# A transformer layer on one core: attention b's norm pair by pair, its projection and the second FFN in one program

## The chip, the cores and the metric

One core of a Trainium2 chip runs the whole kernel. The metric is the device time of one execution in microseconds. The engines are TensorE (PE in the profile; PEld is its weight load), VectorE (DVE), ScalarE (ACT), GpSimd (POOL) and SyncE (SP, which here only issues DMAs). Each runs its own queue in order; semaphores tie them.

## The reference

1024 tokens x of 256 columns go through attention a, an FFN, attention b and the same FFN again, each added to x. Cut to the two parts that the change touches (the names are the reference's):

```python
q = concat([cp @ W_qc, rope(cp @ W_qr)]); k = concat([c @ W_kc, rope(x @ W_kr)]); v = c @ W_v   # 16 heads
probs = softmax(where(causal, q @ k.T / sqrt(192), -inf))
attn = probs @ v + io                      # io: one row for all tokens, from a small sparse branch
x = x + attn.reshape(s, 16 * 128) @ W_o

def bitlinear(x, w):                       # in the FFN: fc (256 to 1024), gelu, proj (1024 to 256)
    xn = layer_norm(x); x_hat = absmax_quant(xn)    # a clip at the row's largest absolute value
    return x_hat @ ternarize(w).T
x = x + bitlinear(gelu(bitlinear(layernorm(x), w_fc)), w_proj)
```

## The kernel before

Tokens lie on 128 partitions in NT = 8 tiles of P = 128. `k.ps` are the 8 PSUM banks of 512 columns. Products that need full precision are made of a high and a low part: ScalarE copies (`hi`, rounded), VectorE or GpSimd subtracts (`lo`), and TensorE multiplies hi by hi, lo by hi and hi by lo.

`attention` (L106) runs attention b for 8 pairs of heads. A pair has 16 steps (`PER`): tile of queries `qt` 0 to 7, two heads each; a step's keys go up to its own tile, so steps get longer (about 1 to 3 us). In step i TensorE makes the scores, then turns the probabilities of step i - 2 (L188), then the values of a finished tile (L201); VectorE takes the maximum (L226) and copies odd turns and the output `k.oT` out of PSUM; ScalarE does the exp with its sum into `k.den` (L252) and the even turns (L244). `QueriesB` (L1650) is the work beside it, placed by step numbers: four query products of the next pair at `HALF_AT` (L1689, into bank 7), ScalarE's copy `raw`, GpSimd's cosine, sine and sum (L1718, L1725, L1760), a DMA swap of halves from SyncE, and the splits `hi` (L1775) and `lo` (L1783) at `SPLIT_AT` = 12 and 15. The output is not yet divided by the sums.

`finish_attention` (L988), a program of its own (each `nc.Block` begins when all engines have ended the one before), does that. VectorE takes the reciprocals of all 8 x 16 sums and splits each in three bf16 parts (L1095 to L1102); TensorE turns them (L1040), ScalarE copies them, and a product with a 0/1 matrix `sel` spreads a head's reciprocal over its 64 partitions (L1018, 512 tokens and a pair at a time); VectorE multiplies (L1082); ScalarE and VectorE or GpSimd split the result (L1063, L1008). W_o is split by ScalarE (L1054) and VectorE (L1104), the row `io @ W_o` is added to x by GpSimd (L1069). Then `project(t)` (L1031) does 24 matmuls a tile, and `add` (L1090) adds to x and takes the statistics. The second half of the tokens is normalised between the first tiles.

`ffn` (L1125), again a program, goes over the 8 tiles: VectorE or GpSimd centre and clip x (`x_all` L1262 to L1265; L1247, L1250), TensorE turns it (L1159), ScalarE and VectorE split it (L1206, L1282), TensorE makes the hidden product `fc` (L1169). ScalarE does Gelu with its sum (L1223), centring (L1230) and squares (L1240), VectorE the maximum and clip (L1275 to L1277), TensorE turns it and makes the output product `proj` (L1180). `ffn_norm` (L1116) makes the scale of all tiles in twelve small steps on VectorE; the last one is L1122. It is called once, when all statistics are there. At the end VectorE scales and adds (L1308), and SyncE stores.

Of the kernel before, what the change touches and what calls it, by code (L numbers as in the profile page):

```python
# [987 lines left out]
def finish_attention(nc, ctx, k, name, ng, sel, row=None):  # L988

    s = Stage(ctx, nc, name)
    parts = [(half, g) for half in range(2) for g in range(ng)]

    def of(n):
        half, g = parts[n]
        return g, slice(half * BANK, (half + 1) * BANK)

    def parts_before(t):

        return range(ng + 2 * t, ng + 2 * t + 2) if 2 * t < ng else ()
    def lo(eng, n, sem):

        g, sl = of(n)
        eng.wait_ge(s("o_hi"), n + 1)
        eng.tensor_tensor(k.o_lo(g, sl), k.oT[:, g, sl], k.o_hi[:, g, sl].bitcast(F32), ALU.subtract).then_inc(s(sem), 1)  # L1008

    with nc.Block() as block:  # L1010

        @block.tensor
        def _(pe):
            def spread_product(n):
                g, sl = of(n)
                if n >= 4:
                    pe.wait_ge(s("o_norm"), n - 3)
                pe.matmul(k.ps[:, n % 4, :], sel[:, g, :], k.rT[:, sl], start=True, stop=True).then_inc(s("spread"), 1)  # L1018

            def project(t):  # L1020
                done = ng if t < 4 else 2 * ng
                pe.wait_ge(s("o_hi"), done)
                pe.wait_ge(s("o_lo_even"), done // 2)
                pe.wait_ge(s("o_lo_odd"), done // 2)
                if t >= 2:
                    pe.wait_ge(s("x_new"), t - 1)
                tokens = slice(t * P, (t + 1) * P)
                for g in range(ng):
                    hi, lo = k.o_hi[:, g, tokens], k.o_lo(g, tokens)
                    for m, (o, w) in enumerate(((hi, k.wo_hi), (lo, k.wo_hi), (hi, k.wo_lo))):  # L1030
                        ins = pe.matmul(k.ps[:, 4 + t % 2, 0:D], o, w[:, g, :],  # L1031
                                        start=(g == 0 and m == 0), stop=(g == ng - 1 and m == 2))
                ins.then_inc(s("proj"), 1)

            if row is not None:
                pe.matmul(k.ps[:, 7, 0:D], k.ones[:, :], row, start=True, stop=True).then_inc(s("row"), 1)
            pe.wait_ge(s("parts"), 1)
            turned = k.ps[0:96, 6, :].bitcast(BF16)
            for t in range(NT):
                ins = pe.transpose(turned[:, t * P:(t + 1) * P], k.r3[:, t, :], k.ident_bf[:, :])  # L1040
            ins.then_inc(s("rT"), 1)
            pe.wait_ge(s("rT_out"), 1)
            for n in range(ng):
                spread_product(n)
            pe.wait_ge(s("w_hi"), 1)
            pe.wait_ge(s("w_lo"), 1)
            for t in range(NT):
                for n in parts_before(t):
                    spread_product(n)
                project(t)  # L1050

        @block.scalar
        def _(act):
            act.activation(k.wo_hi[:, :, :], k.w_out[:, :, :], ACT.Copy).then_inc(s("w_hi"), 1)  # L1054
            if row is not None:
                act.wait_ge(s("row"), 1)
                act.activation(k.row_all[:, :], k.ps[:, 7, 0:D], ACT.Copy).then_inc(s("row_out"), 1)
            act.wait_ge(s("rT"), 1)
            act.activation(k.rT[:, :], k.ps[0:96, 6, :].bitcast(BF16), ACT.Copy).then_inc(s("rT_out"), 1)
            for n in range(len(parts)):  # L1060
                g, sl = of(n)
                act.wait_ge(s("o_norm"), n + 1)
                act.activation(k.o_hi[:, g, sl], k.oT[:, g, sl], ACT.Copy).then_inc(s("o_hi"), 1)  # L1063

        @block.gpsimd
        def _(pool):
            if row is not None:
                pool.wait_ge(s("row_out"), 1)
                pool.tensor_tensor(k.x[:, :, :], k.x[:, :, :], k.row_all[:, :].unsqueeze(1).broadcast_to([P, NT, D]),  # L1069
                                   ALU.add).then_inc(s("x_row"), 1)  # L1070
            for n in range(0, len(parts), 2):
                lo(pool, n, "o_lo_even")

        @block.vector
        def _(dve):
            c = Chain(dve, s("dve"))

            def normalise(n):
                g, sl = of(n)
                o = k.oT[:, g, sl]  # L1080
                dve.wait_ge(s("spread"), n + 1)
                dve.tensor_tensor(o, k.ps[:, n % 4, :], o, ALU.mult).then_inc(s("o_norm"), 1)  # L1082
                if n >= 2 and n % 2 == 0:
                    lo(dve, n - 1, "o_lo_odd")
                if n == len(parts) - 1:
                    lo(dve, n, "o_lo_odd")
# [22 lines left out]
            for t in range(NT):  # L1109
                for n in parts_before(t):  # L1110
                    normalise(n)
                add(t)

def ffn_norm(dve, c, k):  # L1116


# [943 lines left out]
```

## Time and profile before

| | us |
|---|---|
| median of 3 runs (lowest, highest) | 745.59 (745.36, 746.0) |
| profiled execution, its own time | 743.69 |
| its span, first to last instruction | 742.0 |
| TensorE busy, share of the span | 652.8, 88% |
| VectorE, ScalarE, GpSimd busy | 467.6, 413.6, 174.9 |
| mean granted clock of TensorE | 0.953 |
| attention b, first score to the end of the last copy | 314.9 to 628.1 |
| projection program | 628.4 to 676.4 |
| second FFN | 676.9 to 742.0 |

The profile's timeline has a line for a run of like instructions of an engine: start and length in us, source line, output<-input, shapes, count, and in brackets how long the engine had stood idle before and what ended that. Windows give the busy time of each engine in a stretch, with the number of instructions in parentheses; PEclk is the granted clock as a share of 2.4 GHz, 0.50 being 1.2 GHz. Matmuls are pipelined, so a group's length has the end of its last one in it; the distance between two starts is the better measure.

### The profile page before, as it was taken

Reading aid. Unit: us, or ns where it says so; the run is one execution under the profiler, and the core shown is the slowest. Engines: PE = TensorE matmul, PEld = TensorE weight load, DVE = VectorE, ACT = ScalarE, POOL = GpSimd, SP = SyncE. Lnnn points to the kernel's source line nnn. Section 1 sums busy time; section 2 is a strip of 40 time slices with the busy share of each in tenths; the row PEclk is TensorE's granted clock in tenths of the full one; section 3 lists DMA queues with packets and bytes.
Section 4 is the critical chain, followed back from the end, with each engine's and each line's share of the span. In section 5 each row is a group of like instructions: output and inputs, shape, how many; then the busy total and the mean of one; then the engine's idle time right before and its main releaser. Section 6 shows DMA issues by size and latency. Waiting matters only on the chain. (4 is left out here: it accounts for less than half of the span.)

```text
span 742.0 us, 13246 instructions
## 1 busy us (share of the span) xinstructions
PE 652.8 (88%) x4948; PEld 472.0 (64%) x4948; DVE 467.6 (63%) x906; ACT 413.6 (56%) x862; POOL 174.9 (24%) x158
## 2 busy tenths in 40 slices
PE   3999889998689789799999999999999998496886
PEld 2655433334467747467777777777777776285775
DVE  5676889893865764736454545545554655865666
ACT  1557767785278631356565656565565555321794
POOL 4001211121133000043342525251525100622200
PEclk9999999999979999989999999999999999598898
DMA  3000110000290020100000000010101000000001
GB/s 127 1 2 2 59 59 2 3 2 1 53 364 19 0 75 15 29 15 15 15 16 15 16 8 22 1 30 1 30 1 23 8 1 1 1 1 0 1 1 57
DMA packets 11936, 20.33 MB, mean 27 GB/s; under 512 B 2689, under 2 KB 9089, under 8 KB 11745
## 3 DMA queue, kind: packets, MB, share of 16 engines
q1 hardware_dynamic: 11456, 18.64, 8.5%
q8 instruction: 40, 0.66, 0.3%
q10 hardware_dynamic: 416, 0.85, 0.3%
q14 instruction: 24, 0.19, 0.1%
HBM read 13.85 MB, written 1.05 MB: 20 GB/s over the span
## 5 line engine op out<-in xcount | busy, mean ns | idle before, releaser
L226 DVE TENSOR_REDUCE nmax<-banks 128x1 f32<-128x256 f32 (+7 forms) x128 | 96.7, 755 | 114.3 <-PE banks L179 113.8
L177 PE MATMUL banks<-k_hl,q_hl 128*128 128x512 f32 (+3 forms) x576 | 135.3, 362 | 8.0 <-DVE q_hl L1751 5.1
L252 ACT ACTIVATE prob_b<-banks,nmax 128x256 f32<-128x256 f32 (+7 forms) x128 | 94.8, 740 | 49.3 <-DVE nmax L226 47.7
L177 PEld LDWEIGHTS banks<-k_hl,q_hl 128*128 128x128 f32 x576 | 96.9, 191 | 30.8 <-issue 9.6
L758 DVE TENSOR_REDUCE nmp<-banks 128x2 f32<-128x1024 f32 (+3 forms) x96 | 87.7, 953 | 16.0 <-PE banks L647 12.0
L244 ACT ACTIVATE pT_b<-banks 128x512 f32<-128x512 f32 (+2 forms) x96 | 52.0, 542 | 81.1 <-PE banks L188 79.8
L188 PE MATMUL banks<-ident,prob_b 128*128 128x128 f32 x576 | 86.4, 276 | 1.6 <-DVE pT_b L229 1.3
L1718 POOL TENSOR_TENSOR qs<-xn,cos 128x512 f32<-128x512 f32 x28 | 35.8, 1278 | 185.9 <-ACT xn L1697 185.7
L201 PE MATMUL banks<-pT_b,c_tok 128*64 128x128 f32 x1152 | 77.0, 278 | 0.6 <-DVE oT_b L234 0.5
L854 ACT ACTIVATE pT_a<-banks 128x512 f32<-128x512 f32 (+3 forms) x136 | 58.5, 483 | 26.1 <-PE banks L671 25.4
L201 PEld LDWEIGHTS banks<-pT_b,c_tok 128*64 128x64 f32 x1152 | 61.6, 136 | 11.1 <-issue 10.1
L188 PEld LDWEIGHTS banks<-ident,prob_b 128*128 128x128 f32 x576 | 61.8, 141 | 3.7 <-DVE pT_b L229 1.8
L552 POOL TENSOR_SCALAR_AFFINE_SELECT pT_a<-pT_a 128x512 f32<-128x512 f32 x32 | 22.5, 707 | 145.0 <-ACT pT_a L854 122.9
L229 DVE COPY pT_b<-banks 128x128 f32<-128x128 f32 (+3 forms) x96 | 46.3, 482 | 5.4 <-PE banks L188 4.7
L671 PE MATMUL banks<-qT,kT 64*128 64x512 f32 (+3 forms) x192 | 39.9, 420 | 8.5 <-ACT pT_a L854 3.4
L1169 PE MATMUL banks<-t_fc,xqT 128*128 128x512 f32 x128 | 39.6, 460 | 5.2 <-DVE xqT L1282 5.1
L671 PEld LDWEIGHTS banks<-qT,kT 64*128 64x128 f32 x192 | 18.5, 184 | 38.2 <-ACT pT_a L854 15.8
L685 PE MATMUL banks<-pT_a,v_a 128*32 128x512 f32 (+3 forms) x384 | 40.1, 497 | 0.8 <-ACT pT_a L854 0.4
L640 PE MATMUL banks<-kT,qT 64*128 64x512 f32 (+3 forms) x192 | 37.8, 403 | 2.8 <-DVE nmp L758 1.9
L1180 PE MATMUL banks<-t_pr,hT 128*128 128x256 f32 x256 | 38.3, 308 | 1.1 <-ACT qs L1211 0.6
L1760 POOL TENSOR_TENSOR qs<-qs 64x1024 f32<-64x1024 f32 x14 | 33.2, 2373 | 23.9 <-issue 23.4
L1180 PEld LDWEIGHTS banks<-t_pr,hT 128*128 128x128 f32 x256 | 35.6, 213 | 1.6 <-issue 1.5
(258 smaller groups left out, 1156.3 us busy)
## 6 DMA issues: line engine op xcount, KB each, us to landing
qs<-xn SPq DMA_DIRECT2D x28, 128.0 KB, 2.3
wT<-in_w_heads_turned SPq DMA_DIRECT2D x1, 3072.0 KB, 12.4
w_ob<-in_L_attn_b_W_o SPq DMA_DIRECT2D x1, 2048.0 KB, 17.8
xn<-in_w_fc_turned SPq DMA_DIRECT2D x1, 1024.0 KB, 4.9
tok<-in_w_proj_turned SPq DMA_DIRECT2D x1, 1024.0 KB, 8.8
w_idx<-in_L_attn_b_W_idx SPq DMA_DIRECT2D x1, 1024.0 KB, 4.9
out<-x SPq DMA_DIRECT2D x8, 128.0 KB, 1.8
w_qkv<-in_L_attn_a_Wqkv ACTq DMA_DIRECT2D x1, 768.0 KB, 5.5
```

What stands on the lines that cost most here:

```text
L177: ins = pe.matmul(out, q, kk[:, c0:c0 + n], start=(m == 0), stop=(m == len(ps) - 1 and not last))
L188: ins = pe.transpose(k.ps[:, 4 + n % 2, (b % 4) * P:(b % 4 + 1) * P], probs_of(i2, b * P, (b + 1) * P), k.ident[:, :])
L201: ins = pe.matmul(k.ps[width * jj:width * (jj + 1), 6, 0:P], value(b, g * hu + jj), k.pT[:, u % 2, jj, b * P:(b + 1) * P], start=(b == 0), ...
L226: dve.tensor_reduce(k.nmax[:, qt_of[i], units[u][0] * hu + j:units[u][0] * hu + j + 1], scores_of(i), AX.X, ALU.max, negate=True).then_inc ...
L229: take_out(dve, i2, 1, lambda o, a: dve.tensor_copy(o, a).then_inc(s("out_odd"), 1))
L244: take_out(act, i2, 0, lambda o, a: act.activation(o, a, ACT.Copy).then_inc(s("out_even"), 1))
L252: act.activation(probs_of(i, 0, nk), scores_of(i), ACT.Exp, bias=k.nmax[:, qt_of[i], h:h + 1], accum_out=k.den[:, qt_of[i], h:h + 1]).then ...
L671: pe.matmul(exp_bank(i, j)[:, 0:BANK - q0], k.kT[r, 2 * g + p, kt * P:(kt + 1) * P], k.qT[r, 2 * g + p, half * BANK + q0:(half + 1) * BANK ...
L685: ins = pe.matmul(summed()[32 * j:32 * j + 32, q0:BANK], k.v_a[:, kt, 4 * g + j, :], k.pT[:, i % w.SLOTS, j, 0:BANK - q0], start=(kt == 0) ...
L758: dve.tensor_reduce(k.nmp[:, u % 2, ch, qt % 4, 2 * p:2 * p + 2], max_banks(i)[:, :, 0:n], AX.X, ALU.max, negate=True).then_inc(s("max"), 1)
L854: act.activation(out[:, j, :], exp_bank(i, j)[:, 0:BANK - q0], ACT.Exp).then_inc(s("exp"), 1)
L1180: ins = pe.matmul(k.ps[:, 7, 0:D], k.hT[:, t % 2, part, f, :], k.t_pr[:, f, :], start=(f == 0 and part == 0), stop=(f == FO - 1 and part = ...
```

## The change

The reciprocals of pair g are made, turned, spread and multiplied in pair g + 1, at four steps (`NORM_AT`, in the last pair `NORM_AT_LAST`), through bank 7, which the query products use as well; these move to steps 1, 3, 5, 7. The row is added to x at the beginning of attention b, W_o is split in its last pair, and the output of tiles 0 and 1 without the last pair of heads is split there as well. `finish_attention` and the call of `ffn` go; `project_and_ffn` has both in one program. It projects tiles 0 to 2 in the order of what is ready, then 3 and 4, and puts tiles 5, 6 and 7 between the first FFN tiles. `ffn_norm` is called for tiles 0 to 2, then for 3 to 7. The buffers of `q_hl`, `aw1`, `cp1`, `k_hi` and others are used again, so that nothing has to be allocated between the programs. The FFN's own steps are the old ones.

```diff
-    HALF_AT = (0, 3, 6, 9)
+    HALF_AT = (1, 3, 5, 7)
+    NORM_AT = (3, 9, 11, 13)
+    NORM_AT_LAST = (4, 6, 8, 10)
@@ def product(self, pe, m):
+        if m == 4:
+            pe.wait_ge(s("row_out"), 1)
+        if m >= 8 and m % 4 == 0:
+            pe.wait_ge(s("n_mult"), 2 * (m // 4 - 2))
+    def parts(self, dve, c, g):
+        dve.wait_ge(s("exp"), self.PER * (g + 1))
+        if g >= 1:
+            dve.wait_ge(s("n_turned"), g)
+        c.step(dve.reciprocal(k.rden[:, :, :], k.den[:, :, 2 * g:2 * g + 2]))
...
+    def turn_parts(self, pe, g):
+        pe.wait_ge(s("q_raw"), 4 * min(g + 2, self.pairs - 1))
...
+        pe.wait_ge(s("n_parts"), g + 1)
+        turned = k.ps[0:6, 7, :].bitcast(BF16)
+        for t in range(NT):
+            ins = pe.transpose(turned[:, t * P:(t + 1) * P], k.r3[:, t, :], k.ident_bf[:, :])
...
+    def spread(self, pe, g, half, bank):
+        pe.wait_ge(s("n_rT"), g + 1)
...
+        pe.matmul(k.ps[:, bank, :], k.sel_bf[:, :], k.rT[:, half * BANK:(half + 1) * BANK], start=True, stop=True)\
+            .then_inc(s("n_spread"), 1)
@@ def pe(self, pe, i):
+        if i == 1:
+            pe.matmul(k.ps[:, 7, 0:D], k.ones[:, :], k.row[:, :], start=True, stop=True).then_inc(s("row"), 1)
+        g, what = self.norm_at(i)
+        if what == 1:
+            self.turn_parts(pe, g)
+        elif what in (2, 3):
+            self.spread(pe, g, what - 2, 7)
@@ def act(self, act, i):
+            if at in (2, 3):
+                n = slice(4 * (at - 2), 4 * (at - 1))
+                act.wait_ge(s("scores"), self.PER * p)
+                act.activation(k.wo_hi[:, n, :], k.w_vo[:, n, :], ACT.Copy).then_inc(s("w_hi"), 1)
+            if at in (12, 14):
+                t = (at - 12) // 2
...
+                act.activation(k.o_hl[t][0][:, 0:p, :], k.oT[:, 0:p, t * P:(t + 1) * P], ACT.Copy).then_inc(s("o_hi"), 1)
@@ project_and_ffn, tensor queue
+            project(0, range(G - 1))
+            queries.turn_parts(pe, G - 1)
+            project(1, range(G - 1))
+            for half in range(2):
+                queries.spread(pe, G - 1, half, 6 + half)
+            pe.wait_ge(s("o_hi"), 1)
+            pe.wait_ge(s("o_lo"), 1)
+            project(2, range(G - 1))
+            for t in range(3):
+                last_pair(t)
+            pe.wait_ge(ab("n_mult"), 2 * G)
+            for t in range(NT + 3):
+                if t == 1:
+                    tile(3)
+                    tile(4)
+                if 1 <= t < NT + 1:
+                    fc(t - 1)
...
+                    turn(x_turn(t), k.xn[:, t, :], KO)
+                if t == 2:
+                    tile(5)
+                if t == 3:
+                    tile(7)
...
+                if t == 2:
+                    tile(6)
+                if t >= 3:
+                    proj(t - 3)
@@ vector queue
+            queries.parts(dve, c, G - 1)
+            queries.norm(dve, G - 1, 0, 6)
+            for t in range(3):
+                last_lo(t)
+            queries.norm(dve, G - 1, 1, 7)
+            add(0)
+            x_all(0)
+            add(1)
+            x_all(1)
+            o_lo(4)
+            add(2)
+            dve.wait_ge(s("x_stat"), 3)
+            ffn_norm(dve, c, k, slice(0, 3)).then_inc(s("scale"), 1)
+            for t in range(NT + 2):
+                if t < NT:
+                    lo(x_turn(t), k.xqT[:, t % 3], KO, 0)
+                if t == 0:
+                    add(3)
+                    x_max(2)
+                    add(4)
...
+                if t == 3:
+                    dve.wait_ge(s("x_stat"), NT)
+                    ffn_norm(dve, c, k, slice(3, NT)).then_inc(s("scale"), 1)
@@ gpsimd queue
+            o_lo(3)
+            centre(2)
+            o_lo(5)
+            clip(2)
```

## Rows read from the trace of the kernel before

**Rows 1.** Windows: length, then busy us of PE, PEld, DVE, ACT, POOL, and clock.

```profile
586.70:620.30 33.60, 32.32 (x294) 26.39 (x294) 19.15 (x37) 19.39 (x46) 0.00 (x0) 1.00 0.01 1
...
628.40:676.90 48.50, 34.00 (x218) 28.08 (x218) 32.61 (x55) 13.13 (x19) 15.12 (x9) 0.79 0.00 1
...
676.90:703.00 26.10, 18.87 (x79) 15.09 (x80) 18.02 (x47) 16.34 (x30) 8.24 (x11) 0.74 0.00 1
```

**Rows 2.** Timeline of the projection program's start, each engine by itself: start, length, instruction.

```profile
630.75 6.59 DVE L1104 TENSOR_TENSOR k_hl<-w_vo,aw 128x2048 fp32r<-128x2048 f32 x1
...
630.68 4.51 POOL L1069 TENSOR_TENSOR x<-x,row_all 128x2048 f32<-128x2048 f32 x1 [51.12 <-ACT row_all L1057]
...
630.88 0.65 PE L1040 MATMUL banks<-ident_bf,r 128*96 128x128 bf16 x8 [1.77 <-DVE r L1099]
...
631.57 1.02 ACT L1059 ACTIVATE rT<-banks 96x1024 bf16<-96x1024 bf16 x1 [0.97 <-PE banks L1040]
...
646.61 0.55 PE L1031 MATMUL banks<-aw,o_hi_b 128*128 128x256 f32 x1 [2.86 <-DVE cp_lo L1008]
```

**Rows 3.** Timeline, VectorE: residual adds of projection tiles 1, 2, 6, 7, last statistics.

```profile
655.46 0.43 DVE L1090 TENSOR_TENSOR x<-banks,x 128x256 f32<-128x256 f32 x1 [0.32 <-PE banks L1031]
...
658.77 0.43 DVE L1090 TENSOR_TENSOR x<-banks,x 128x256 f32<-128x256 f32 x1 [0.29 <-PE banks L1031]
...
672.43 0.42 DVE L1090 TENSOR_TENSOR x<-banks,x 128x256 f32<-128x256 f32 x1 [1.78 <-PE banks L1031]
...
675.30 0.42 DVE L1090 TENSOR_TENSOR x<-banks,x 128x256 f32<-128x256 f32 x1 [1.77 <-PE banks L1031]
...
676.23 0.18 DVE L1093 BATCH_NORM_AGGREGATE mv<-stats 128x2 f32<-128x6 f32 x1
```

**Rows 4.** Timeline, VectorE at the start of the FFN program, and GpSimd beside it.

```profile
676.95 0.35 DVE L1262 TENSOR_SCALAR xn<-x,mv 128x256 f32<-128x256 f32 x1 [0.55 <-PEq L1010]
...
677.98 0.63 DVE L1265 TENSOR_SCALAR xn<-xn,xbig 128x256 f32<-128x256 f32 x1
...
679.74 0.41 DVE L1265 TENSOR_SCALAR xn<-xn,xbig 128x256 f32<-128x256 f32 x1
...
680.40 0.16 DVE L1120 TENSOR_SCALAR var<-mv 128x8 f32<-128x8 f32 x1
...
682.62 0.23 DVE L1122 TENSOR_SCALAR sc_fc<-rstd,gamma 128x8 f32<-128x8 f32 x1
...
676.97 1.95 POOL L1247 TENSOR_SCALAR xn<-x,mv 128x256 f32<-128x256 f32 x2 [14.33 <-POOLq L1010]
```

**Rows 5.** Timeline, TensorE: the hidden products of FFN tiles 0 and 3.

```profile
680.64 3.75 PE L1169 MATMUL banks<-t_fc,xqT 128*128 128x512 f32 x8 [1.53 <-DVE xqT L1282]
...
700.38 2.04 PE L1169 MATMUL banks<-t_fc,xqT 128*128 128x512 f32 x8
```

**Rows 6.** Timeline: ScalarE's Gelu of FFN tile 3, VectorE's maximum of the same tile.

```profile
703.01 1.11 ACT L1223 ACTIVATE h<-banks,sc_fc 128x1024 f32<-128x1024 f32 x1
...
705.67 1.22 DVE L1275 TENSOR_REDUCE big<-hc 128x1 f32<-128x1024 f32 x1 [1.58 <-ACT hc L1230]
```

**Rows 7.** Whom TensorE waited for in attention b (320 to 628): us, times, longest.

```profile
PE banks L177 <- issue: 1.1, 1, 1.1
```

**Rows 8.** VectorE's splits in attention b (ns min/median/max); then one, with GpSimd beside it.

```profile
L1783 DVE TENSOR_TENSOR q_hl<-qs,q_hl x14: 1224/1226/2217, 344.6 to 588.0; 128x1024 fp32r<-128x1024 f32 x14
...
578.88 1.75 DVE L1783 TENSOR_TENSOR q_hl<-qs,q_hl 128x1024 fp32r<-128x1024 f32 x1 [1.58 <-ACT q_hl L1775]
...
577.18 2.38 POOL L1760 TENSOR_TENSOR qs<-qs 64x1024 f32<-64x1024 f32 x1 [3.82 <-issue]
```

**Rows 9.** VectorE's products with the reciprocals, projection program (ns min/median/max).

```profile
L1082 DVE TENSOR_TENSOR oT_b<-banks,oT_b x16: 673/683/691, 637.3 to 661.1; 128x512 f32<-128x512 f32 x16
```

**Rows 10.** Windows of 1 us around a gap of TensorE, columns as in the first group.

```profile
694.00:695.00 1.00, 0.00 (x0) 0.00 (x0) 0.93 (x3) 1.00 (x3) 0.00 (x0) 1.00 0.00 0
...
697.00:698.00 1.00, 1.00 (x6) 1.00 (x6) 0.51 (x3) 1.00 (x2) 0.54 (x1) 0.50 0.00 0
```

More of the change, by code:

```diff
@@ L985, in _ @@
                     add(t - 2)
[L988 to L1086, printed above, removed]
-            def add(t):
-                dve.wait_ge(s("proj"), t + 1)
-                dve.tensor_tensor(k.x[:, t, :], k.ps[:, 4 + t % 2, 0:D], k.x[:, t, :], ALU.add).then_inc(s("x_new"), 1)
-                dve.wait_ge(s("x_new"), t + 1)
-                c.step(dve.bn_stats(k.stats[:, t, 0:6], k.x[:, t, :]))
-                c.step(dve.bn_aggr(k.mv[:, t, :], k.stats[:, t, 0:6]))
-            c.step(dve.reciprocal(k.den[:, :, :], k.den[:, :, :]))
-            for part in range(3):
-                r = k.r3[:, :, 32 * part:32 * part + NH]
-                if part == 2:
-                    dve.tensor_copy(r, k.den[:, :, :]).then_inc(s("parts"), 1)
-                else:
-                    c.step(dve.tensor_copy(r, k.den[:, :, :]))
-                    c.step(dve.tensor_tensor(k.den[:, :, :], k.den[:, :, :], r, ALU.subtract))
-            dve.wait_ge(s("w_hi"), 1)
-            dve.tensor_tensor(k.wo_lo[:, :, :], k.w_out[:, :, :], k.wo_hi[:, :, :].bitcast(F32), ALU.subtract).then_inc(s("w_lo"), 1)
-            for n in range(ng):
-                normalise(n)
-            if row is not None:
-                dve.wait_ge(s("x_row"), 1)
[L1109 to L1112, printed above, removed]
@@ L1786, in dve_first @@
     def dve_first(self, dve):
+        self.chain = Chain(dve, self.s("n_dve"))
         for m in range(2):
@@ L1838, in pool @@
             self.rope(pool, h + 1)
+        pool.wait_ge(s("q_rope"), NH - 2)
+        for n in range(2):
+            part = slice(4 * n, 4 * n + 4)
+            pool.wait_ge(s("w_hi"), n + 1)
+            pool.wait_ge(s("scores"), self.PER * (self.pairs - 1))
+            pool.tensor_tensor(k.wo_lo[:, part, :], k.w_vo[:, part, :], k.wo_hi[:, part, :].bitcast(F32), ALU.subtract)\
+                .then_inc(s("w_lo"), 1)
+        g = self.pairs - 1
+        for t in range(2):
+            hi, lo = k.o_hl[t]
+            pool.wait_ge(s("o_hi"), t + 1)
+            pool.wait_ge(s("n_mult"), 2 * g - 1)
+            pool.wait_ge(s("q_prod"), 2 * NH)
+            pool.tensor_tensor(lo[:, 0:g, :], k.oT[:, 0:g, t * P:(t + 1) * P], hi[:, 0:g, :].bitcast(F32), ALU.subtract)\
+                .then_inc(s("o_lo"), 1)
     def sync_first(self, sp):
```

348 lines of the change are left out of this document (322 added, 26 removed).

## The prediction

> **What bounds the kernel now.** I read the page's strips first, then windows by stage, then the timeline of each engine where a stage ends. In a pair of heads of attention b TensorE is busy 32.32 of 33.60 us at full clock [rows 1]; the reader is to see that VectorE, ScalarE and GpSimd have 14 us or more to spare there. In the whole of attention b (320 to 628 us) it waited once for longer than a microsecond, 1.1 us, at the second step of the last pair [rows 7]. So any instruction added to TensorE there lengthens the kernel, and one added to another engine need not.
>
> Behind attention b it is the other way round. The projection program (628.4 to 676.9) has 34.00 us of TensorE in 48.50, at a mean clock of 0.79; the FFN up to its fourth Gelu (676.9 to 703.0) has 18.87 in 26.10 at 0.74 [rows 1]. The first projection matmul runs at 646.61, 18.2 us after the program begins [rows 2]. Two things stand in front of it: the split of W_o on VectorE, 6.59 us, and eight products with the reciprocals with their splits. From there TensorE sets the pace, 675.30 - 672.43 = 2.87 us a tile [rows 3]. Then the FFN waits for a clip of tile 0 and its first product is at 680.64, at half clock: 3.75 us for 8 matmuls against 2.04 for the same 8 of tile 3 [rows 5]. I take 628.4 as T = 0. Before ends at T + 113.6 (742.0 - 628.4).
>
> **Part 1, the norm inside attention b.** Added to TensorE for each of 7 pairs: 8 turns of reciprocals and 2 spread products. The two spreads cost (658.77 - 655.46) - 2.87 = 0.44 us, the longer period of a projection tile that has them [rows 3]. The 8 turns took 0.65 us as recorded [rows 2], with the pipeline's end in it: I take 0.5, bounds 0.4 and 0.65. Sum 0.94 a pair, 6.6 us for seven, on the path since TensorE bounds the stage. Added to VectorE a pair: six small operations on 16 columns (the like are 0.17 to 0.23 us, by the scale's twelve in 680.40 to 682.85 [rows 4]), about 1.3 us, and two products of 0.68 [rows 9]. Added to ScalarE: a copy of 1.02 [rows 2]. These lie in the idle time of those engines. The four query products of a pair move from steps 0, 3, 6, 9 to 1, 3, 5, 7 and cost the same: nothing, as TensorE is full at either place, and the chain behind them (copy, GpSimd, DMA swap) starts no later in three of four.
>
> New waits: TensorE at step 9 waits for ScalarE's raw copy of the product of step 7, at 11 for the copy of the turned reciprocals; all scores, turns and value products queue behind. Laid over the timeline of a pair, the first is ready some 0.5 us early and the second about when TensorE comes. VectorE at step 13 multiplies behind a split that already came late. Bounds: 0 and 0.7 us a pair (two thirds of the longest present wait). I take 0 to 0.1 a pair. Once each: the sum of x and the row, 4.51 us on GpSimd [rows 2], now runs beside the first steps, where VectorE has two splits; the split of W_o (wo_hi on ScalarE at steps 2 and 3 of the last pair, wo_lo on GpSimd) runs beside the six small operations; the row's product adds 0.3 to 0.6 on TensorE. Together I take 1.4 with the above, bounds 0 and 6.4. Part 1: +8.0 us, bounds 6 and 13.
>
> **Part 2, the start of the new program.** Removed from the path: W_o's split, seven of eight pairs' products and splits. TensorE has work from T on: three tiles without their last pair, the last pair's turns and spreads, then the last pair's matmuls: 3 x 2.87 + 0.5 + 0.44 = 9.6. What it needs (six small operations, 1.3; the copy, 1.0; two products of 0.68) is ready inside that time. After that VectorE is the bound, since its queue is in order: add and statistics of a tile 676.41 - 675.30 = 1.1, clip of a tile 678.61 - 676.95 = 1.66 [rows 3, 4]. From y(0) at T + 9.2: twice 2.76, the split of tile 4's output 1.23 (the 1024-column split of [rows 8]), the add of tile 2 1.1, the scale of three tiles 2.45 [rows 4], the split of xqT 0.42: T + 19.9. TensorE meanwhile does tiles 3 and 4, T + 12.7 (GpSimd's split of tile 3 ends then: y(0) at 9.2, ScalarE about 1.05 by its 1.02 for as many columns [rows 2], GpSimd 2.37) to T + 18.8. First hidden product: T + 20.0, against T + 52.2 before (680.64).
>
> **Part 3, tiles 5 to 7 between the FFN's first tiles.** TensorE from the first hidden product to the end of the fourth: four hidden products at 1.9 (the 2.04 less the end of the pipeline), one output product 1.9 (as many columns), two hidden turns 1.0 each and three input turns 0.25 each (8 and 2 matmuls at the 0.12 of a projection matmul, 2.87 / 24), three tiles 8.6 = 20.9, and three waits for VectorE of together 2.8 that I find when I lay out the queues (for the split of tile 1's input, for its clip, for the add of tile 5): T + 43.7. VectorE: the add of tile 7 ends at T + 40.6, clip of a hidden tile 2.3 (its maximum 1.22 [rows 6], and 1.1 for the clip and its bounds, estimated from the 0.41 of a quarter of the columns [rows 4]), scale of the other five tiles 2.45: T + 45.4, and the fourth Gelu waits for that scale. From the fourth Gelu (703.01 before [rows 6]) the code is the same: 742.0 - 703.0 = 39.0. So T + 84.4, were everything free of collision.
>
> **Two terms that trace rows bound only from both sides.** First GpSimd beside VectorE. VectorE's 6.59 us split began 0.07 us after GpSimd's sum of 4.51; a 1024-column split of 1.23 took 1.75 when GpSimd's operation ran 0.68 us into it [rows 2, 8]. So an operation with two inputs in SBUF stands still while GpSimd works. In the new program GpSimd's splits of tiles 3, 5 and 7 (2.37 us each, the length of its 1024-column operation [rows 8]) lie beside the clip of tile 0 and the scale's twelve steps. Beside GpSimd's centring the clip took 0.63 instead of 0.41 [rows 4]. Bounds: 0 and 5.6 (2.37 for the clip, 0.9 + 2.37 for the scale). I take 2.5, as the one row for a clip is near zero and the rows for two inputs near full. Second the clock. After TensorE's gap at 693.3 to 695.9 the granted clock was 0.50 at 697 to 698 [rows 10], its lower level, 1.2 GHz. The new start has a gap of like length at T + 9.9 to 12.5, another before the first hidden product if VectorE is late. Half clock doubles a tile (2.87 more) or a hidden product (1.87 more [rows 5]). Bounds 0 and 3, taken 2. So T + 88.9, bounds 84.4 and 93.
>
> By the Trainium skill (SBUF — State Buffer, Who interferes with whom) the pair of ports that VectorE and GpSimd share is an exclusive lock that a tensor_scalar in a 2-port mode takes as well as an operation with two SBUF inputs. The rows for two inputs agree; the clip's 0.63 beside GpSimd does not show a full block. By the rule alone the collisions would cost the upper bound; that result is rival 2.
>
> **The sum.** Behind attention b: 113.6 - 88.9 = 24.7 less. In it: 8.0 more. Net -16.7. The profiled execution was 743.69 (span 742.0), the median of the runs 745.59. 743.69 - 16.7 = 727.0; on the median 728.9.
>
> **The rivals.** *1, nothing collides*: GpSimd's splits fall into VectorE's PSUM operations and the clock stays up: -29.2 + 6.5 to 7.5, so 723. For it: the clip's small loss. Against: the gap at T + 9.9 is as long as the one that cost the clock. *2, the lock in full*: the clip of tile 0 and the scale wait for GpSimd's splits, TensorE stands before the first hidden product and falls to half clock; T + 93, with attention b at 8 to 13 for the same collisions in its small operations: 733 to 738. For it: the two-input rows. Against: the clip row. *3, slower than before*: TensorE's three new stops a pair (steps 9, 11, 13). ScalarE's copy stands behind an exp, VectorE's product behind a late split, and every score behind them. At 1.1 us each, the longest wait now seen [rows 7], that is 3.3 a pair, 23 in all: 752. It decides from (24.7 - 8.0) / 7 = 2.4 us a pair on. For it: the order of the queues is written by hand and the split before step 13 is late. Against: turns come two steps behind their scores, which gives 2 to 3 us of slack. *4, it doesn't overlap*: the adds, scales and splits in VectorE's one queue hold the FFN until the projection is over; only the start's 18.2 - 9.7 = 8.5 is gained, 8.0 lost: 745, no change. Against: the layout above has the first hidden product 32 us earlier.
>
> **How the numbers follow.** Forecast 0.48 (724 to 733), rival 1 0.20, rival 2 0.24, rival 3 0.05, rival 4 0.03. The likeliest gives 728.9. The range takes in most of rivals 1 and 2: 721.5 to 738.0. What a measurement of this kernel can tell from no change is about 0.2% (1.5 us). Faster 0.92, within 0.2% 0.03, slower 0.05.
>
> **What would show it.** Part 1: the time between the same GpSimd step of two neighbouring pairs grows by 0.9 to 1.1 us, and TensorE's waits in attention b stay under 4 us in all. Part 2: projection matmuls within 0.5 us of the last value product; the first hidden product 20 to 26 us after the new program begins; before it VectorE without a gap. Part 3: the fourth Gelu at T + 45 to 54, and 39 us from there to the end. The locks: clips or small scale steps of 1 to 2.5 us beside a GpSimd split. Wrong would be: pairs over 41.5 us apart, which would take the gain back; or a ScalarE queue in which the splits of tiles 5 to 7 (1.0 each) ahead of the first Gelus set the pace, which I counted as covered by VectorE.

## The result, and the profile after

| | before | after |
|---|---|---|
| median of 4 runs each (lowest, highest) | 745.48 (742.3, 746.0) | 735.42 (734.72, 737.82) |
| profiled execution, its own time | 743.69 | 736.03 |
| its span | 742.0 | 734.3 |

The ratio is 0.989, with a 95% interval of 0.985 to 0.9931: faster, clear of noise but by little. As a ratio that is 8.2 us, the two medians differ by 10.1, and 16.7 was forecast. The first score of attention b stands at 314.86 in the profile before and at 316.79 after, although little is changed ahead of it; over all the kernels of this study it stands anywhere from 314.9 to 319.8, in the kernel before with one changed line at 319.79. So I compare stretches that begin and end inside the changed part. T is the first projection matmul after (643.60), and 628.4 before, as in the prediction. The distances are differences of starts.

| stretch, us | before | after | forecast of the difference, free of collisions |
|---|---|---|---|
| first score of attention b to T | 313.6 | 326.8 | +8.0 (6 to 13) |
| T to the first hidden product | 52.2 | 25.2 | -32.2 |
| first hidden product to fourth Gelu | 22.4 | 24.6 | +3.0 |
| fourth Gelu to the end | 39.0 | 40.95 | 0 |
| T to the end | 113.6 | 90.7 | -29.2; with 4.5 for collisions and clock -24.7 |

Behind T the change brought 22.9 us, within 1.8 of the forecast. In attention b it cost 13.2, not 8.0. -22.9 + 13.2, and 1.9 for the later first score, are the 7.7 us between the two profiled executions, within 0.1.

Windows of the kernel after: its pair with the norm and the three stretches behind T (length, busy us of PE, PEld, DVE, ACT, POOL, clock); they answer to [rows 1].

```profile
562.30:602.50 40.20, 39.06 (x330) 30.00 (x328) 23.92 (x46) 23.37 (x50) 14.95 (x10) 1.00 0.06 14
643.60:668.80 25.20, 18.96 (x133) 17.73 (x133) 16.88 (x43) 7.34 (x11) 7.73 (x4) 0.86 0.00 1
668.80:693.40 24.60, 21.56 (x144) 18.95 (x144) 18.91 (x51) 16.65 (x30) 8.99 (x9) 1.00 0.00 1
693.40:734.30 40.90, 30.82 (x198) 26.62 (x198) 27.41 (x57) 27.39 (x52) 2.00 (x3) 0.94 0.08 27
```

TensorE is still the bound in a pair, and the 48.5 and 26.1 us of [rows 1] have become 49.75 together. Waits of TensorE in attention b after, which answer to [rows 7]; and then two lines of the same view of the kernel before, shown here because the prediction passed them by (total, times, longest):

```profile
PE banks L2031 <- DVE r L2016: 2.9, 1, 2.9
PE banks L177 <- issue: 1.1, 1, 1.1
PE banks L1904 <- ACT row_all L2108: 0.6, 1, 0.6
PE banks L201 <- DVE oT_b L234: 0.5, 1, 0.5
PE banks L2046 <- ACT rT L2039: 0.4, 1, 0.4
PE banks L188 <- ACT pT_b L244: 0.3, 1, 0.3
PE banks L177 <- ACT prob_b L252: 0.3, 1, 0.3
```

```profile
PE banks L177 <- ACT prob_b L252: 1.8, 7, 0.3
PE banks L188 <- DVE pT_b L229: 1.3, 2, 0.9
```

The waits after add up to 6.1 us; all those of the kernel before between 320 and 628 already to 5.7. The first line of after is new: TensorE stood 2.9 us in the last pair for the parts of the reciprocals. The timeline after, in that place, each engine by itself:

```profile
605.78 4.69 POOL L2149 TENSOR_TENSOR q_hl<-w_vo,q_hl 128x1024 fp32r<-128x1024 f32 x2 [20.44 <-ACT q_hl L2117]
...
607.92 0.24 DVE L2013 RECIPROCAL rden_b<-den 128x16 f32<-128x16 f32 x1
608.20 2.30 DVE L2016 CAST r<-rden_b 128x16 bf16<-128x16 f32 x1
610.54 0.18 DVE L2021 TENSOR_TENSOR rden_b<-rden_b,r 128x16 f32<-128x16 f32 x1
...
611.49 0.61 PE L2031 MATMUL banks<-ident_bf,r 128*6 128x128 bf16 x8 [2.86 <-DVE r L2016]
```

A cast of 16 columns took 2.30 us; the next one took 0.18, and the reciprocal of 16 columns ahead of it, also beside GpSimd, 0.24. The slowed cast ended at 610.50, when GpSimd's second product of the wo_lo split did (605.78 + 4.69 = 610.47). The same pattern stands twice behind T:

```profile
655.27 2.35 POOL L1398 TENSOR_TENSOR aw<-oT_b,aw 128x1024 fp32r<-128x1024 f32 x1 [7.21 <-ACT aw L1340]
...
655.28 2.49 DVE L1453 TENSOR_SCALAR xn<-x,mv 128x256 f32<-128x256 f32 x1
...
659.01 0.66 PE L1264 MATMUL banks<-ident,xn 128*128 128x128 f32 x2 [4.19 <-DVE xn L1456]
659.32 5.47 PE L1236 MATMUL banks<-q_hl,aw 128*128 128x256 f32 x24
...
664.50 2.40 POOL L1398 TENSOR_TENSOR k_hl<-oT_b,k_hl 128x1024 fp32r<-128x1024 f32 x1
...
664.52 2.39 DVE L92 SCALAR_TENSOR_TENSOR rstd<-tmp,rstd 128x3 f32<-128x3 f32 x1
...
668.78 2.06 PE L1278 MATMUL banks<-t_fc,xqT 128*128 128x512 f32 x8 [1.17 <-issue]
```

The centring of tile 0 began 0.01 us behind GpSimd's split of tile 3 and took 2.49 (tile 1's takes 0.35); a step on three columns took 2.39 (its next two copies 0.16). Between them TensorE stood 4.19 us, and tile 3 then took 5.47 us for 24 matmuls. In the last microsecond of that standing the clock is already at 0.50:

```profile
658.00:659.00 1.00, 0.00 (x0) 0.03 (x1) 0.93 (x4) 0.00 (x0) 0.00 (x0) 0.50 0.00 0
```

For the steps of a pair I use one table more, made from the starts of the mask product L179, which every step has once (the timeline of TensorE). The time of step n is the start of its L179 less that of step n - 1. Columns: the kernel before; before with only the query products moved; after without the norms of seven pairs; after; each spread twice; the norm at even steps; the better places. Steps of pair 3 (counted from 0); then the distance of two pairs in the middle, and the last pair's from its first to its last L179.

| step | before | moved | no norms | after | twice | even | places |
|---|---|---|---|---|---|---|---|
| 9 | 2.81 | 1.50 | 1.51 | 2.23 (turn) | 2.23 | 1.50 | 1.49 |
| 10 | 2.57 | 2.56 | 2.57 | 2.57 | 2.57 | 3.12 (turn) | 3.12 |
| 11 | 1.68 | 1.68 | 1.68 | 2.19 (spread) | 2.41 | 1.68 | 1.68 |
| 12 | 3.08 | 3.08 | 3.07 | 3.07 | 3.07 | 3.39 (spread) | 3.40 |
| 13 | 1.95 | 1.95 | 1.97 | 2.47 (spread) | 2.68 | 1.95 | 2.46 (spread) |
| 14 | 3.57 | 3.57 | 3.57 | 3.58 | 3.57 | 5.30 (spread) | 3.58 |
| 15 | 2.86 | 2.87 | 2.85 | 2.35 | 2.25 | 2.25 | 2.36 |
| pair | 38.87 | 38.97 | 38.98 | 40.24 | 40.55 | 41.10 | 39.86 |
| last pair | 31.64 | 31.63 | 31.64 | 36.27 | 38.10 | 37.85 | 33.35 |

The marks of a turn or spread hold for the pairs before the last, which has its turn at step 6 and its spreads at 8 and 10 wherever it has them.

### The profile page after: what moved, and what is told of

The parts are those of the page before. It is cut to its first block and busy times, and to the rows that moved or that the text cites. A ratio compares the mean times of both kernels' runs of the same rounds, so it can differ in the third digit from the quotient of the medians.

```text
span 734.3 us, 13454 instructions
## 1 busy us (share of the span) xinstructions
PE 655.5 (89%) x5004; PEld 468.3 (64%) x5004; DVE 476.0 (65%) x956; ACT 420.2 (57%) x865; POOL 182.8 (25%) x157
## 5 line engine op out<-in xcount | busy, mean ns | idle before, releaser
L177 PE MATMUL banks<-k_hl,q_hl 128*128 128x512 f32 (+3 forms) x576 | 137.6, 366 | 6.5 <-DVE q_hl L1966 5.1
L201 PE MATMUL banks<-pT_b,c_tok 128*64 128x128 f32 x1152 | 77.0, 278 | 0.6 <-DVE oT_b L234 0.5
L201 PEld LDWEIGHTS banks<-pT_b,c_tok 128*64 128x64 f32 x1152 | 61.6, 136 | 11.1 <-issue 10.1
L671 PE MATMUL banks<-qT,kT 64*128 64x512 f32 (+3 forms) x192 | 41.1, 435 | 8.3 <-ACT pT_a L854 3.4
L685 PE MATMUL banks<-pT_a,v_a 128*32 128x512 f32 (+3 forms) x384 | 43.3, 533 | 0.8 <-ACT pT_a L854 0.4
L1940 POOL TENSOR_TENSOR xn<-xn,sin 64x512 f32<-64x512 f32 x28 | 35.8, 1278 | 2.2
L1904 PE MATMUL banks<-cp,aw 128*128 128x512 f32 x64 | 35.1, 631 | 0.6 <-ACT row_all L2108 0.6
L1998 DVE TENSOR_TENSOR q_hl<-qs,q_hl 128x1024 fp32r<-128x1024 f32 x14 | 17.2, 1225 | 23.3 <-ACT q_hl L1990 23.3
```

The costliest lines, as they stand in the source:

```text
L177: ins = pe.matmul(out, q, kk[:, c0:c0 + n], start=(m == 0), stop=(m == len(ps) - 1 and not last))
L201: ins = pe.matmul(k.ps[width * jj:width * (jj + 1), 6, 0:P], value(b, g * hu + jj), k.pT[:, u % 2, jj, b * P:(b + 1) * P], start=(b == 0), ...
L671: pe.matmul(exp_bank(i, j)[:, 0:BANK - q0], k.kT[r, 2 * g + p, kt * P:(kt + 1) * P], k.qT[r, 2 * g + p, half * BANK + q0:(half + 1) * BANK ...
L685: ins = pe.matmul(summed()[32 * j:32 * j + 32, q0:BANK], k.v_a[:, kt, 4 * g + j, :], k.pT[:, i % w.SLOTS, j, 0:BANK - q0], start=(kt == 0) ...
```

## The experiments

Times are those of the profiled execution of each; line numbers in rows are those of each kernel and shift by up to 8. "Attention b" is first score to T. Where an expectation counts it from the first mask product, 0.67 us is to be added. All but the last two were executed once, so they are read by stretches, and not by their whole time.

**Everything but the norms.** The normalisation of seven pairs is left out.

```diff
-        places = self.NORM_AT_LAST if p == self.pairs - 1 else self.NORM_AT
+        places = ()                     # and the waits for what is left out
```

> Left out: the norm of seven of the eight pairs (their parts, turns, spread products, copies and multiplications), so that only the last pair's output is divided by its sums. All else of the changed kernel stays. Theory (a pair's turns and spreads cost TensorE 1.76 us, and the last pair pays 3 to 3.5 more for the wait at the parts): attention b from its first score to the new program falls by 7 x 1.76 + 3.2 = 15.5 us, from 326.8 to about 311; the pair distance falls to 38.4 or 38.5. Rival (the prediction's terms, 0.94 a pair, with nothing won by the moved products; the rest of the 13.2 us then lies in the row, the splits of W_o and the first outputs): a fall of 7 to 9 us, to about 318.

Attention b 314.7, so 12.1 less; between the two forecasts. The pair went to 38.98 and not to 38.4: the theory had put the shorter step 15 down to the moved products, and without the norm that step is 0.50 longer again. So a pair's norm costs 1.26 net: turn 0.72, spreads 0.51 and 0.50, less 0.50 at step 15. The rows that tell where those 0.50 go are those of TensorE ahead of the scores of step 15 in this kernel:

```profile
468.13 1.02 PE L188 MATMUL banks<-ident,prob_b 128*128 128x128 f32 x7
469.41 0.97 PE L177 MATMUL banks<-k_hl,q_hl 128*128 128x512 f32 x3 [0.25 <-ACT prob_b L252]
```

The scores start 1.28 us behind the first of the seven transposes. In the kernel after the same two starts are 0.77 apart (471.85 and 472.62) with no wait recorded, and with each spread twice 0.69 (474.70 and 475.39). So the wait for ScalarE's exp is worth about 0.6 us by the starts, of which the view records 0.25, as it counts only from the recorded end of the transposes. It was there before the change, seven times (the line shown above); the second spread pushes TensorE past most of it.

**The moved products alone**, in the kernel before.

```diff
-    HALF_AT = (0, 3, 6, 9)
+    HALF_AT = (1, 3, 5, 7)
```

> The kernel before with one line of the change alone: the four query products of a pair at steps 1, 3, 5, 7 instead of 0, 3, 6, 9. The prediction took this at nothing. Theory by the steps of the changed kernel (step 14 to 15 0.51 us shorter, 1 to 2 0.15 shorter, the product at 7 0.2 dearer): the pair distance falls from 38.87 to 38.4 or 38.5, attention b by 3 us. Rival (those differences come from the norm's products, not from the move): 38.87 within 0.1.

The rival held for the pair: 38.97, 0.10 more. In the whole, attention b fell by 1.7 (313.6 to 311.9): only the first two and the last of the seven pair distances moved by more than 0.1 (38.08, 39.88 and 38.08 to 36.03, 38.99 and 39.00), the first and the last in part because the product at step 0 is counted to the pair before. By the steps the 1.7 are 0.7 in the first pair and 1.5 in step 15 of two others (3.85 and 3.38 to 2.87), less 0.1 a pair; the two waits for VectorE's copy of a turn, 1.3 us in the view of the kernel before, are gone from that of this one. (Its whole time, 747.21 beside 740.82, was longer by what lies ahead of attention b.) With the kernel without norms, 13.2 us are then divided into: products moved -1.7, all that is done once +2.8 (314.7 - 311.9), norms +12.1, of which six pairs 7.5 and the last pair 4.6 (36.27 - 31.64). The 2.8 lie in the first pair (38.74 to the next pair's first step, against 36.03), where the row is; in the last pair, where W_o and the first outputs are split, the two kernels have 31.64 and 31.63.

**Each spread twice.**

```diff
+        if g < self.pairs - 1:
+            pe.matmul(k.ps[:, bank, :], k.sel_bf[:, :], k.rT[...], start=True, stop=True)
         pe.matmul(k.ps[:, bank, :], k.sel_bf[:, :], k.rT[...], start=True, stop=True)
```

> Each of the two spread products of pairs 0 to 6 is issued twice in a row, into the same bank: 14 more matmuls of 128 x 512. Theory (a stop in the stream of scores has a fixed price of 0.2 to 0.3 us beside its columns, and the second matmul of a pair shares it): the pair distance grows by 0.43 to 0.5 us, from 40.24 to about 40.7, each spread step by 0.22. Rival (a spread matmul costs 0.51 us wherever it stands): plus 1.02 a pair, to 41.3.

Steps 11 and 13 grew by 0.22 and 0.21: the theory, for the step. A stop of TensorE behind transposes costs 0.3 us beside its columns. The pair grew by 0.31, under the 0.43 of the theory, as step 15 gave another 0.10. The last pair grew by 1.8. Its two doubled spreads, at steps 8 and 10, are 0.43 of it. The rest, 1.4, is the clock: TensorE's wait there was as long as before (2.85), but this time the clock was at 0.50 behind it, the eight turns took 1.01 us instead of 0.61, and steps 6 and 7 6.07 and 1.47 instead of 5.03 and 1.12:

```profile
615.18 1.01 PE L2031 MATMUL banks<-ident_bf,r 128*6 128x128 bf16 x8 [2.85 <-DVE r L2016]
```

The kernel with even steps shows the same (1.01, after a wait of 2.84). Side by side, TensorE's timeline at step 11, first without the norm, then after:

```profile
457.85 0.72 PE L188 MATMUL banks<-ident,prob_b 128*128 128x128 f32 x5
458.32 1.30 PE L177 MATMUL banks<-k_hl,q_hl 128*128 128x512 f32 x6
```

```profile
460.54 0.72 PE L188 MATMUL banks<-ident,prob_b 128*128 128x128 f32 x5
461.19 0.38 PE L2046 MATMUL banks<-rT,sel_bf 6*128 6x512 bf16 x1
461.51 1.32 PE L177 MATMUL banks<-k_hl,q_hl 128*128 128x512 f32 x6
```

Behind the five transposes scores start 0.47 us after them; the spread 0.65. So 0.18 is lost ahead of it, and 0.32 passes from its start to the next.

**Two waits more.**

```diff
+            pe.wait_ge(s("n_turned"), g + 1)
+            pe.wait_ge(s("n_parts"), g + 1)
```

> Two semaphore waits that are already met are put ahead of each of the two spread products of pairs 0 to 6; nothing else is changed. An isolated spread costs 0.51 us where its columns account for 0.22. Theory A (the rest is the price of the place: behind transposes, where scores otherwise follow without a gap): two more waits cost under 0.03 us each, the pair distance stays within 0.1 of 40.24. Theory B (the rest is the price of a waiting instruction on TensorE, some 0.15 us for each): the spread step 10 to 11 grows by 0.3 us, the pair distance to 40.5 or more.

40.23 and step 11 at 2.19: theory A, as far as it says that the waits are not the price. Two waits that are already met cost nothing here.

**The norm at even steps**, where value products (L201) and not transposes stand ahead of it.

```diff
-    NORM_AT = (3, 9, 11, 13)
+    NORM_AT = (3, 10, 12, 14)
```

> The turns and the two spreads of a pair stand at steps 10, 12 and 14 instead of 9, 11 and 13, that is, behind value products and not behind transposes; in the last pair, where they already stand at even steps, the second spread costs 0.32 us (2.89 against 2.57), at odd steps of the other pairs 0.51. Theory A (the price of the place): the turn costs 0.5 and the spread at 12 0.32 instead of 0.72 and 0.51; the one at 14 still falls into the wait for the exp of step 13. The pair distance falls from 40.24 to 39.8 or 39.9, attention b by 2.5 us. Theory B (a stop costs the same wherever it stands): 40.2 to 40.3; if the wait at step 14 no longer takes up the second spread, 40.5 or more.

The pair came to 41.10. Theory A missed it; of theory B its last clause, 40.5 or more, held. The steps tell them apart all the same: the turn cost 0.55 instead of 0.72, the spread at 12 0.32 instead of 0.51, as theory A had it. What neither had is at step 14, 1.73 more:

```profile
467.78 1.31 PE L201 MATMUL banks<-pT_b,c_tok 128*64 128x128 f32 x20
470.44 0.37 PE L2046 MATMUL banks<-rT,sel_bf 6*128 6x512 bf16 x1 [1.35 <-DVE oT_b L2054]
...
468.47 1.23 DVE L1998 TENSOR_TENSOR q_hl<-qs,q_hl 128x1024 fp32r<-128x1024 f32 x1 [1.59 <-ACT q_hl L1990]
469.61 0.68 DVE L2054 TENSOR_TENSOR oT_b<-banks,oT_b 128x512 f32<-128x512 f32 x1
```

The second spread needs bank 7 back, and the multiplication that empties it stood in VectorE's queue behind the query split of step 12 (1.23 us, and its wait for ScalarE). It is the mechanism of rival 3, which this placing has and the change doesn't.

**GpSimd's wo_lo behind the parts.**

```diff
         pool.wait_ge(s("q_rope"), NH - 2)
+        pool.wait_ge(s("n_parts"), self.pairs - 1)
```

> GpSimd starts the split wo_lo in the last pair only once VectorE has made the three parts of the reciprocals (a wait for n_parts >= 7). Theory (the two stand in each other's way: VectorE's cast of the parts took 2.30 us instead of 0.18 while wo_lo ran, and TensorE stood 2.9 us before the turn): the cast is back under 0.3 us, step 5 to 6 of the last pair falls from 5.03 to 1.8 to 2.2 us, and attention b from its first score to the new program is 2.5 to 3.2 us shorter (326.8 to about 324). Rival (the parts are late for another reason, for instance the exps in front of them): TensorE still waits 2 us or more there and attention b changes by under 0.5 us.

```profile
607.35 0.18 DVE L2016 CAST r<-rden_b 128x16 bf16<-128x16 f32 x1
...
608.52 0.61 PE L2031 MATMUL banks<-ident_bf,r 128*6 128x128 bf16 x8 [0.74 <-DVE r L2016]
```

The cast is back at 0.18, attention b at 324.5, 2.3 less, a little under the 2.5 of the theory. Step 6 of the last pair fell from 5.03 to 2.90, not to 1.8 to 2.2: the collision was 2.1 us, and TensorE still waits 0.74 because the parts are begun at step 4 and turned at 6 (begun at step 3, in the kernel with better places below, step 6 is 2.10). So the stall of 2.9 has two causes, which the theory had as one.

**GpSimd's split of tile 5 behind the scale.**

```diff
             centre(2)
+            pool.wait_ge(s("scale"), 1)
             o_lo(5)
```

> GpSimd starts its split of tile 5's output only when VectorE has made the scale of tiles 0 to 2. Theory (VectorE's third small step took 2.39 us instead of 0.16 since GpSimd's split began 0.02 us before it; the scale is what the fourth Gelu's chain hangs on): all twelve steps are at 0.16 to 0.25, the first hidden product comes 2.0 to 2.4 us earlier, at T + 23, and the end at T + 88.5 to 89.5. Rival (the queue of TensorE with tiles 3 and 4 sets the first hidden product, as its half clock does): only 0.9 to 1.2 us are gained there, the idle time that TensorE had, and T + 89.5 to 90; the later split of tile 5 takes some of it back.

All twelve steps took 0.16 to 0.35. First hidden product at T + 23.8, 1.4 earlier:

```profile
668.89 0.28 PE L1236 MATMUL banks<-q_hl,cp 128*128 128x256 f32 x1
669.01 2.02 PE L1278 MATMUL banks<-t_fc,xqT 128*128 128x512 f32 x8
```

It now follows tile 4 at once: of 2.2 us taken from VectorE 1.4 arrived, and then tiles 3 and 4 on TensorE come last. For this product the result lies between theory and rival. The end is at T + 88.15, earlier than either had it, but the end is the less certain measure (see below, Part 2).

**All three waits**, the third ahead of the split of tile 3.

```diff
+            pool.wait_ge(s("x_clip_dve"), 1)
             o_lo(3)
```

> Three waits on GpSimd's queue: wo_lo behind the last parts, the split of tile 3 behind the clip of tile 0, the split of tile 5 behind the first scale. Theory (each of the three collisions with VectorE is on the path): attention b 2.1 us shorter, as in the first of these kernels; the clip of tile 0 2.1 us earlier, so that TensorE's gap before it is about 2 us instead of 4.2; then the first hidden product at T + 21 to 22.5 and the end at T + 87 to 88.5. Rival (one collision is only exchanged for another: tile 3's split then meets the centring of tile 1, and its projection waits for it): first hidden product at T + 23 or later, end at T + 89 to 91.

```profile
654.19 2.35 POOL L1398 TENSOR_TENSOR aw<-oT_b,aw 128x1024 fp32r<-128x1024 f32 x1 [8.70 <-DVE xn L1458]
...
655.16 1.53 DVE L1455 TENSOR_SCALAR xn<-x,mv 128x256 f32<-128x256 f32 x1
...
656.68 4.61 PE L1236 MATMUL banks<-q_hl,aw 128*128 128x256 f32 x24 [2.02 <-POOL aw L1398]
...
663.97 1.99 PE L1278 MATMUL banks<-t_fc,xqT 128*128 128x512 f32 x8
```

First hidden product at T + 22.96, end at T + 87.3. The end is as the theory had it; the first hidden product is 0.5 later than its 22.5 and at the edge of the rival, which is partly right too: tile 3's split meets tile 1's centring, which waits 1.2 us; but that is cheaper than the 2.1 of tile 0's. TensorE now stands 2.06 and 2.02 us, and its clock falls as it did after 4.19. The first hidden product is 0.8 earlier than with the wait for the scale alone.

**The clock.** The same with eight idle matmuls in each of the two gaps.

```diff
+            def fill():
+                for _ in range(8):
+                    pe.matmul(k.ps[:, 1, :], k.ident_bf[:, :], k.mask2[...], start=True, stop=True)
+            fill()                      # ahead of the first turn of x
...
+                    fill()              # ahead of tile 3
```

> The kernel with three waits on GpSimd, and two groups of eight idle matmuls (128 x 512, bf16, 1.7 us a group at full clock) on TensorE, one ahead of the first turn of x and one ahead of tile 3, where it stood 2.06 and 2.02 us and tile 3 then took 4.61 us for 24 matmuls at 0.50. Theory (the fall of the clock costs tile 3 1.7 us, and with it the first hidden product, behind which nothing else is late): tile 3 in 2.9 to 3.1 us, first hidden product 0.8 to 1.1 us earlier (T + 22.0), where VectorE's scale then bounds it, end at T + 86 to 86.5. Rival (VectorE's chain bounds it already, 662.46 + 0.42 against 663.97, or the fillers delay the turn by what they save): first hidden product within 0.3 of T + 22.96, end within 0.3 of T + 87.3.

Windows of this kernel over the end of the gap and the start of tile 3, then its tile 3:

```profile
656.00:658.00 2.00, 1.64 (x9) 0.74 (x7) 1.93 (x3) 0.96 (x2) 1.54 (x1) 1.00 0.00 0
658.00:660.00 2.00, 2.00 (x19) 2.00 (x18) 1.93 (x5) 0.00 (x0) 0.00 (x0) 1.00 0.00 0
```

```profile
657.68 3.09 PE L1236 MATMUL banks<-q_hl,aw 128*128 128x256 f32 x24 [0.36 <-POOL aw L1404]
```

Full clock, tile 3 in 3.09 us instead of 4.61, first hidden product at T + 22.01 and the end at T + 86.4: the theory. Half clock in tile 3 cost 0.95 us here. The two pairs of kernels with and without the idle matmuls agree (22.96 and 22.99 without, 22.01 and 22.02 with them).

**Better places and the three waits.** Turn at 10, spreads at 12 and 13, the first multiplication ahead of VectorE's maximum of step 12; the last pair's parts a step earlier.

```diff
-    NORM_AT = (3, 9, 11, 13)
-    NORM_AT_LAST = (4, 6, 8, 10)
+    NORM_AT = (3, 10, 12, 13)
+    NORM_AT_LAST = (3, 6, 8, 10)
@@ def dve(self, dve, i):
+        g, what = self.norm_at(i + 1)
+        if what == 2 and (i + 1) // self.PER < self.pairs - 1:
+            self.norm(dve, g, 0, 7)
```

> The kernel with three waits on GpSimd, and the norm's places in a pair changed: turn at 10 and first spread at 12 (behind value products), the first multiplication ahead of VectorE's maximum of step 12, second spread at 13, where the wait for the exp of step 13 takes it up; in the last pair the parts are made one step earlier. Theory (the price of the place, by the rows of the kernel with even steps: 0.55 and 0.32, the second spread 0 net): pair distance 39.8 to 39.95 instead of 40.24, last pair 33.4 to 33.6 instead of 34.12, attention b 2.6 to 3.2 us shorter (323.95 to about 321); with the end at T + 87.3 about 727.5, ratio to before 0.979 to 0.982. Rival (at 12 and 13 in a row the second spread waits for the first multiplication, or that holds up VectorE's maximum of step 12): pair distance 40.2 or more, nothing gained.

Pair 39.86, last pair 33.35 (0.05 under its bound), attention b 321.5 (320.8 from the first mask product), end at T + 87.5: the theory. Median of 6 runs 730.22 beside 746.13 of 11 of the kernel before, ratio 0.9798 (0.9757 to 0.9839).

**All together**, with the idle matmuls.

> The changed places, the three waits on GpSimd and the two groups of idle matmuls in one kernel. The parts of the theory should add up: pair distance 39.86, attention b (first score to the new program) 320.8, first hidden product at T + 22.0, end at T + 86.4; span about 727 where the first score stands at 319, ratio to before 0.976 to 0.982. Rival (they don't add up, for instance since the shorter attention b changes what GpSimd meets behind it): end later than T + 87.3 or attention b over 321.5.

Pair 39.85, attention b 321.4 (320.7), first hidden product at T + 22.02, end at T + 86.45: they add up. The norm's new places brought 3.3 us (324.7 to 321.4). Median 728.43 beside 743.76, ratio 0.9796 (0.9754 to 0.9837). The 1 us of the clock shows in the stretch and is too small for the ratio. The intervals of both kernels lie below that of the change itself (0.989, 0.985 to 0.9931).

## Why the prediction was wrong

The direction was as forecast, and behind T the sum came out within 1.8 us. The step that failed is Part 1, the cost of the norm inside attention b: +8.0 with bounds of 6 and 13, where it was 13.2, just outside its own bounds. That the median, 735.42, still fell into 721.5 to 738.0 is due to the width of the range; the saving was about half of the forecast. Term by term:

- *The turns and spreads, 0.94 a pair.* They cost 1.73 gross (0.72 + 0.51 + 0.50) and 1.26 net. The 0.44 for two spreads came from a projection tile that has both together [rows 3]; in attention b each is a stop of its own, behind transposes 0.3 us dearer than its columns. The turn is 0.55 behind value products and 0.72 behind transposes; 0.5 was the forecast. Over seven pairs these are 2.2 us more than 6.6 (7 x 1.26 = 8.8). The row that I took stood in other surroundings than the work would.
- *"So any instruction added to TensorE there lengthens the kernel".* Not the second spread: its 0.50 fell into a wait that is worth 0.6 by the starts and was recorded as 0.25, seven times. I had read the longest wait of the view [rows 7] and not its most frequent one.
- *The moved products, nothing.* 0.10 a pair, and -1.7 in the whole, from the first two pairs and the last but one, where two waits for VectorE went. Not foreseen, in favour of the change.
- *What is done once, 1.4 with the new waits.* It was 2.8 for the row in the first pair, nothing for the splits by themselves, and in the last pair another 3.4: 2.1 for the cast behind wo_lo, 0.7 since the parts are begun late, 0.5 for the copy of the turned reciprocals (its step 8 took 3.01 instead of 2.17, of which 0.32 is the spread). The prediction named the neighbourhood ("runs beside the six small operations") and priced it within 1.4; its own bound of 6.4 held it (2.8 + 3.4 = 6.2). Of the 2.8 the trace shows the row's product (step 1: 1.62 instead of 0.78) and a wait of 0.6 for its copy; the rest lies in steps 3 and 4. There the granted clock stayed at 0.50 until 10 us behind the first score, in the kernel that has only its products moved until 4 us behind it; how much of the rest is clock was not taken apart by a run.

Together: 8.8 + 6.2 - 1.7 = 13.3, for 13.2 measured. Two of the signs that the prediction named showed it too: the distance of two pairs grew by 1.37 (38.87 to 40.24) and not by 0.9 to 1.1, and TensorE's waits in attention b were not under 4 us, which they had not been before the change either.

Part 2: forecast T + 20.0 free of collisions and 20 to 26 with them, measured T + 25.2; with tile 0's and the scale's collision exchanged for one of 1.2, and at full clock, it stood at T + 22.0. Part 3: first hidden product to fourth Gelu 24.6 where 25.4 was laid out (45.4 - 20.0); fourth Gelu to the end 40.95, though in the other changed kernels, with the same code there, it is 39.8 to 41.1, so 39.0 was short by about 1 to 2. T + 90.7 for 88.9; in the kernels with the same code behind T the end lies at T + 89.7 to 91.9. Their first hidden product lies at T + 25.15 to 25.20, so it is the surer measure of the two. The 1.8 missing behind T are 0.7 more for collisions and clock (25.2 - 20.0 = 5.2, for 4.5) and 1.9 more in the last stretch, less 0.8 in the middle one.

On the two terms that I bounded from both sides: 2.5 was taken for collisions, since a clip had lost only 0.2 us beside GpSimd's centring [rows 4]. The three runs with waits on GpSimd show 2.1 us in attention b, and 3.4 (90.7 - 87.3) behind T, of which 2.2 stand at the first hidden product (25.2 - 22.96); the other 1.2 are no more than kernels with the same code differ by. For the clock 2 was taken; filling the gaps gave 0.95. By the Trainium skill (SBUF — State Buffer, Who interferes with whom) a tensor_scalar or a cast that runs in a 2-port mode contends with GpSimd for the shared ports, and whoever issues first holds them for the whole instruction. The measured 2.49 and 2.30 us agree with it; the prediction had let one short row speak against it. In that row GpSimd did not have one operation of 1.95 us but two centrings of about 1, the second of which began when the clip did (678.0); VectorE lost 0.22. It is no measure of a GpSimd product of 2.35 us with two inputs.

Of the rivals, the second was nearest in its mechanism (the lock in full, and TensorE at half clock ahead of the first hidden product), and its 733 to 738 held the median. In part that is luck: attention b cost 13.2, outside its 8 to 13 and mostly not by collisions, and the end lay at T + 90.7, before its T + 93. Its chance of 0.24 was too low for what the rows said. Rival 3 did not come about: TensorE's waits in attention b are 6.1 us in all against 5.7 before, nearly half of it in one place; the kernel with even steps shows its mechanism.

## What to carry to other kernels

Price an added instruction of the bounding engine by a row at which it stands alone between the same neighbours, not by one in which it is grouped, and look in the view of waits for the small ones that recur: they are places where an addition can be free, and by the starts they may be longer than recorded. If a stretch of small operations on VectorE is on the path, look at what GpSimd is doing in that moment; a wait of one line on GpSimd, which has time, was worth 2.3 us in attention b, and at the first hidden product 1.4 and 0.8. Judge such a change by stretches with the same first and last instruction, since what lies ahead of it moved by up to 4.9 us from kernel to kernel.

## What the runs showed of the hardware

A VectorE operation on 16 or even 3 columns took 2.30 and 2.39 us beside a GpSimd product with two inputs in SBUF, and 0.18 and 0.16 once the two were kept apart; a centring of 256 columns with one SBUF input took 2.49 instead of 0.35. The 2.49 and 2.39 came again, to 0.01 us, in each of the four other kernels that leave this code as it is. Beside such a GpSimd product the reciprocal of 16 columns took 0.24, and in the kernel with three waits VectorE's addition out of PSUM and its statistics ran at their usual length (0.42 at 654.03 and 0.43 at 654.48, while GpSimd ran from 654.19 to 656.54). A single bf16 matmul of 512 columns among scores costs 0.51 us behind transposes, 0.32 behind value products, and 0.22 behind another of its kind; why the place has a price no run here shows. Two waits that are already met, ahead of each spread, changed the pair by 0.01 us. The clock at the same gap is not always the same: after 2.86 us it stayed full in the kernel after and in that with two waits more, after 2.85 and 2.84 it fell in two others; two gaps of 2.06 and 2.02 with one short turn between were followed by half clock, and eight idle matmuls in each kept it full.
